# A new operation order between the second feed-forward chunk and the attention loop, with each normalization in four separate parts

## What was changed

Nothing is computed otherwise: the same instructions run on each engine. What changes is the order of TensorE, ScalarE and VectorE between the second feed-forward chunk and the loop over `STEPS`. GpSimd's order stays. `normalize(u)` becomes four calls `normalize_part(u, q)`, of 128, 256, 384 and 512 columns; the first also makes the reciprocals, and the last alone signals `s_norm`, for which `turn_probs(u, 0)` waits. In the stretch, other VectorE work now stands between these parts. The loop itself still calls all four together.

```diff
@@ -1022,71 +1022,71 @@
 
                 down_tile(0, 1, HT - 1, 0)
                 down_tile(0, 1, HT - 1, 1)
+                scores(3, 0)
                 turn_probs(0, 0)
+                down_tile(0, 1, HT - 1, 2)
                 turn_probs(0, 1)
-                scores(3, 0)
+                down_tile(0, 1, HT - 1, 3)
                 turn_probs(0, 2)
-                down_tile(0, 1, HT - 1, 2)
-                down_tile(0, 1, HT - 1, 3)
                 turn_probs(1, 0)
+                turn_probs(1, 1)
+                turn_latent_x(4)
+                turn_probs(1, 2)
...
                 scores(6, 0)
                 scores(6, 1)
+                turn_probs(5, 0)
+                turn_probs(5, 1)
                 scores(6, 2)
                 scores(7, 0)
+                scores(7, 1)
                 query_tile(5, 0)
+                turn_probs(5, 2)
+                scores(7, 2)
                 query_tile(5, 1)
-                scores(7, 1)
-                scores(7, 2)
                 values(2)
                 scores(8, 0)
                 scores(8, 1)
                 turn_probs(6, 0)
                 scores(8, 2)
                 turn_probs(6, 1)
+                turn_probs(6, 2)
                 absorb(3)
                 value_weights(1)
-                turn_probs(6, 2)
                 for u in STEPS:
                     for n in range(3):
                         if u < UNITS:
@@ -1340,72 +1340,72 @@
...
+                exponentials(6, 0)
+                values_hi(1)
                 probs_turned(5, 0)
-                queries_hi(3, 1)
-                swapped(4, 0)
-                swapped(4, 1)
+                exponentials(6, 1)
                 probs_turned(5, 1)
-                probs_turned(5, 2)
-                values_hi(1)
-                exponentials(6, 0)
-                exponentials(6, 1)
-                queries_hi(4, 0)
                 exponentials(6, 2)
                 exponentials(7, 0)
+                probs_turned(5, 2)
+                queries_hi(4, 0)
+                exponentials(7, 1)
+                swapped(5, 0)
+                exponentials(7, 2)
                 queries_hi(4, 1)
-                swapped(5, 0)
-                exponentials(7, 1)
                 swapped(5, 1)
-                exponentials(7, 2)
                 probs_turned(6, 0)
                 exponentials(8, 0)
+                values_hi(2)
                 exponentials(8, 1)
-                values_hi(2)
+                absorbed(3)
                 exponentials(8, 2)
                 value_weights(1)
-                absorbed(3)
+                probs_turned(6, 1)
                 queries_hi(5, 0)
-                probs_turned(6, 1)
                 probs_turned(6, 2)
                 queries_hi(5, 1)
                 for u in STEPS:
@@ -1690,15 +1690,20 @@
                                                          low[:, u % 4, q:q + 1])
                 ins.then_inc(s_mx, 1)
 
+            def normalize_part(u, q):
+                if q == 0:
+                    dve.wait_ge(s_exp, 4 * (u + 1))
+                    nc.vector.reciprocal(recip[:, u % 4], sums[:, u % 4]).then_inc(s_rcp, 1)
+                    dve.wait_ge(s_rcp, u + 1)
+                i, N = SCORE[q][2], (q + 1) * P
+                ins = nc.vector.tensor_scalar(PR[u % 4][:, i:i + N], PR[u % 4][:, i:i + N],
+                                              recip[:, u % 4, q:q + 1], None, ALU.mult)
+                if q == QT4 - 1:
+                    ins.then_inc(s_norm, 1)
+
             def normalize(u):
-                dve.wait_ge(s_exp, 4 * (u + 1))
-                nc.vector.reciprocal(recip[:, u % 4], sums[:, u % 4]).then_inc(s_rcp, 1)
-                dve.wait_ge(s_rcp, u + 1)
-                for q in range(4):
-                    i, N = SCORE[q][2], (q + 1) * P
-                    ins = nc.vector.tensor_scalar(PR[u % 4][:, i:i + N], PR[u % 4][:, i:i + N],
-                                                  recip[:, u % 4, q:q + 1], None, ALU.mult)
-                ins.then_inc(s_norm, 1)
+                for q in range(QT4):
+                    normalize_part(u, q)
 
             def values_lo(pb):
                 dve.wait_ge(s_othi, pb + 1)
@@ -1757,67 +1762,85 @@
...
                 row_max(5, 1)
-                row_max(5, 2)
-                normalize(4)
+                normalize_part(4, 0)
+                normalize_part(4, 1)
+                normalize_part(4, 2)
+                normalize_part(4, 3)
                 rotary(3, 0)
                 rotary(3, 1)
                 rotary_sines(3)
-                normalize(5)
+                row_max(5, 2)
                 value_weights(0)
+                normalize_part(5, 0)
+                normalize_part(5, 1)
+                normalize_part(5, 2)
+                normalize_part(5, 3)
                 row_max(6, 0)
+                row_max(6, 1)
                 rotary(4, 0)
                 rotary(4, 1)
                 rotary_sines(4)
-                row_max(6, 1)
                 row_max(6, 2)
+                row_max(7, 0)
                 values_lo(1)
-                row_max(7, 0)
+                normalize_part(6, 0)
                 row_max(7, 1)
-                normalize(6)
+                normalize_part(6, 1)
                 row_max(7, 2)
+                normalize_part(6, 2)
+                normalize_part(6, 3)
+                normalize_part(7, 0)
                 row_max(8, 0)
+                row_max(8, 1)
                 rotary(5, 0)
-                row_max(8, 1)
+                normalize_part(7, 1)
                 rotary(5, 1)
+                normalize_part(7, 2)
                 row_max(8, 2)
                 rotary_sines(5)
-                normalize(7)
+                normalize_part(7, 3)
+                absorbed(3)
                 values_lo(2)
                 value_weights(1)
-                absorbed(3)
                 for u in STEPS:
                     if u < UNITS:
                         row_max(u, 0)
```

More of the change, by code:

```diff
@@ L1024, in attention @@
                 down_tile(0, 1, HT - 1, 1)
+                scores(3, 0)
                 turn_probs(0, 0)
+                down_tile(0, 1, HT - 1, 2)
                 turn_probs(0, 1)
-                scores(3, 0)
+                down_tile(0, 1, HT - 1, 3)
                 turn_probs(0, 2)
-                down_tile(0, 1, HT - 1, 2)
-                down_tile(0, 1, HT - 1, 3)
                 turn_probs(1, 0)
+                turn_probs(1, 1)
+                turn_latent_x(4)
+                turn_probs(1, 2)
                 scores(3, 1)
+                turn_latent_x(5)
+                project(4)
+                project(5)
                 scores(3, 2)
[L1034 to L1038, removed]
                 turn_latent_x(6)
-                project(5)
                 turn_latent_x(7)
-                values(0)
+                turn_probs(2, 0)
+                turn_probs(2, 1)
                 turn_latents(4)
@@ L1046, in attention @@
                 project(7)
+                values(0)
+                turn_probs(2, 2)
                 scores(4, 0)
-                turn_probs(2, 0)
                 scores(4, 1)
-                turn_probs(2, 1)
-                turn_probs(2, 2)
                 turn_latents(6)
-                scores(4, 2)
-                scores(5, 0)
                 turn_latents(7)
                 turn_probs(3, 0)
+                scores(4, 2)
+                turn_probs(3, 1)
+                scores(5, 0)
+                turn_probs(3, 2)
                 scores(5, 1)
-                scores(5, 2)
-                turn_probs(3, 1)
-                turn_probs(3, 2)
                 query_tile(3, 0)
                 query_tile(3, 1)
-                values(1)
-                value_weights(0)
+                scores(5, 2)
                 turn_probs(4, 0)
                 turn_probs(4, 1)
+                value_weights(0)
                 query_tile(4, 0)
                 turn_probs(4, 2)
-                turn_probs(5, 0)
+                values(1)
                 query_tile(4, 1)
-                turn_probs(5, 1)
-                turn_probs(5, 2)
                 scores(6, 0)
                 scores(6, 1)
+                turn_probs(5, 0)
+                turn_probs(5, 1)
                 scores(6, 2)
                 scores(7, 0)
+                scores(7, 1)
                 query_tile(5, 0)
+                turn_probs(5, 2)
+                scores(7, 2)
                 query_tile(5, 1)
-                scores(7, 1)
-                scores(7, 2)
                 values(2)
@@ L1342, in attention @@
                 latent_inputs_hi(4)
+                latent_inputs_hi(5)
                 probs_turned(1, 1)
-                latent_inputs_hi(5)
                 probs_turned(1, 2)
@@ L1347, in attention @@
                 squares(4)
+                squares(5)
+                scaled(4)
                 latent_inputs_hi(6)
-                scaled(4)
```

(86 more changed lines are left out.)

## The program it belongs to

```python
x = x + 0.5 * ffn(layernorm(x))          # (2, 512, 512), hidden 1376, LoRA rank 16
x = x + attention(layernorm(x))          # 32 heads, causal, latent ranks 192 and 64
x = x + 0.5 * ffn(layernorm(x))

def ffn(x):
    gate, up = lora(x, gate_w, gate_a, gate_b), lora(x, up_w, up_a, up_b)
    return lora(silu(gate) * up, down_w, down_a, down_b)

def attention(x):
    q = rmsnorm(x @ Wq_a, q_a_ln_w) @ Wq_b                 # 128 plain + 64 rotary columns per head
    compressed, k_pe = split(x @ Wkv_a)                    # 64 and 64 columns
    k_nope, v = split(rmsnorm(compressed, kv_a_ln_w) @ Wkv_b)
    q_pe, k_pe = rope(q_pe), rope(k_pe)
    scores = concat(q_nope, q_pe) @ concat(k_nope, k_pe).T * 192 ** -0.5
    probs = softmax(where(causal, scores, min))
    return (probs @ v) @ Wo
```

## Baseline

| | us |
|---|---|
| median of 3 runs (lowest, highest) | 893.75 (893.71, 893.84) |
| the profiled execution's own time | 893.69 |
| span of its trace | 892.0 |
| TensorE busy | 878.3 (98%) |
| VectorE busy | 551.8 (62%) |
| ScalarE busy | 474.0 (53%) |
| GpSimd busy | 239.8 (27%) |

### Profiler output for the unedited kernel

The page is one execution under the profiler, slowest core; times in us unless marked ns, Lnnn a source line. Parts: engine busy times, 40 slices in busy tenths (PEclk is TensorE's granted clock), DMA queues, the critical chain, the costliest instruction groups (busy, mean ns, idle before and its releaser), DMA issues.

```text
span 892.0 us, 13405 instructions
## 1 busy us (share of the span) xinstructions
PE 878.3 (98%) x4791; PEld 709.3 (80%) x4791; DVE 551.8 (62%) x1474; ACT 474.0 (53%) x1188; POOL 239.8 (27%) x286
## 2 busy tenths in 40 slices
PE   8999999999999999999999999999999999999998
PEld 7788888888876778787878777777877788888886
DVE  7877563444798777777777777777776721232222
ACT  5332223334699788888888878888876200010000
POOL 3002122231215534534354434433340130000000
PEclk9999999999999999999999999999999999999999
DMA  9974411100101111001110111010015910000001
GB/s 304 356 309 176 178 30 51 57 1 2 70 5 58 38 48 48 30 19 49 48 48 1 48 48 48 4 46 27 28 55 226 428 70 1 1 30 18 1 1 47
DMA packets 17362, 68.09 MB, mean 76 GB/s; under 512 B 2128, under 2 KB 3808, under 8 KB 14480
## 3 DMA queue, kind: packets, MB, share of 16 engines
q1 hardware_dynamic: 16880, 66.35, 20.2%
q10 hardware_dynamic: 416, 0.89, 0.3%
HBM read 47.84 MB, written 19.40 MB: 75 GB/s over the span
## 4 chain that ended last, share of the span: by engine, by line
PE 91%; DVE 4%; ACT 3%; issue 1%; DMA 1%; POOL 0%; SPq 0%; ACTq 0%; POOLq 0%
PE bank L666 27%; PE bank L679 13%; PE bank L899 13%; PE bank L971 9%; PE bank L944 7%; PE bank L923 7%; PE bank L854 2%; PE bank L834 2%; PE bank L855 2%; PE bank L857 2%; PE bank L856 2%; PE bank L858 2%; PE bank L823 1%; PE bank L733 1%; PE bank L633 1%; DVE PR L1699 1%
## 5 line engine op out<-in xcount | busy, mean ns | idle before, releaser
L666 PE MATMUL bank<-XT,W 128*128 128x512 f32 x1056 | 251.1, 391 | 0.7 <-ACT XT L1120 0.6
L666 PEld LDWEIGHTS bank<-XT,W 128*128 128x128 f32 x1056 | 196.6, 188 | 41.5 <-issue 0.8
L1276 ACT ACTIVATE PR<-PR,low 128x512 f32<-128x512 f32 (+3 forms) x256 | 142.6, 558 | 55.7 <-DVE low L1688 55.2
L554 POOL TENSOR_TENSOR QF<-QF,SB 64x512 f32<-64x512 f32 x64 | 82.1, 1282 | 237.6 <-DVE SB L1672 235.1
L1146 ACT ACTIVATE S<-bank 128x512 f32<-128x512 f32 x44 | 26.3, 598 | 194.0 <-PE bank L666 194.0
L1688 DVE CUSTOM_DVE_ANT_0 PR<-bank,mask 128x512 f32<-128x512 f32 (+3 forms) x256 | 116.2, 486 | 21.1 <-PE bank L899 18.4
L1513 DVE TENSOR_TENSOR H<-bank,S 128x512 f32<-128x512 f32 x44 | 30.4, 690 | 149.6 <-PE bank L666 149.6
L679 PE MATMUL bank<-W,HH 128*128 128x512 f32 x352 | 109.8, 393 | 1.1 <-issue 1.1
L923 PE MATMUL bank<-ident,PR 128*128 128x128 f32 x640 | 101.3, 275 | 4.3 <-DVE PR L1699 4.0
L1287 ACT COPY PT<-bank 128x512 f32<-128x512 f32 (+1 forms) x192 | 93.6, 512 | 21.4 <-PE bank L923 20.7
L971 PE MATMUL bank<-WVO,OT 128*128 128x512 f32 x384 | 102.2, 403 | 0.0
(11 more groups left out here) (146 smaller groups left out, 1233.2 us busy)
## 6 DMA issues: line engine op xcount, KB each, us to landing
w_scratch<-W SPq DMA_DIRECT2D x11, 1536.0 KB, 5.5
W<-w_scratch SPq DMA_DIRECT2D x11, 1536.0 KB, 10.0
PV<-in_pair_v SPq DMA_DIRECT2D x16, 576.0 KB, 3.8
WF<-in_ffn_w SPq DMA_DIRECT2D x10, 768.0 KB, 12.7
PQ<-in_pair_q SPq DMA_DIRECT2D x16, 448.0 KB, 4.5
xres<-in_x SPq DMA_DIRECT2D x4, 256.0 KB, 5.7
xres<-in_x SPq DMA_DIRECT2D x1, 1024.0 KB, 15.8
out<-xres SPq DMA_DIRECT2D x1, 1024.0 KB, 4.2
```

The costliest lines, as they stand in the source:

```text
L554: nc.gpsimd.tensor_tensor(QF[r, h, :], QF[r, h, :], SB2[r, :], ALU.add).then_inc(s_qadd, 1)
L666: mm = pe.matmul(b[:], W[slot(j, n)][:, 2 * i + w, k * P:(k + 1) * P], XT[:, x, k, :], start=((k, w, x) == order[0]), stop=((k, w, x) == o ...
L1276: nc.scalar.activation(PR[u % 4][:, i:i + N], PR[u % 4][:, i:i + N], ACT.Exp, bias=low[:, u % 4, q:q + 1], scale=-1.0, accum_out=sums[:, u ...
```

## Timing with the edit

Change in run time: +0.22%.

The changed kernel takes 895.88 us (median of 12 runs, 895.54 to 896.78) where the kernel before takes 893.75 us (12 runs beside it). The ratio is 1.0022, 95% interval 1.0014 to 1.0030: slower by 2.1 us. The profiled execution took 895.89 us, its span is 894.2 us against 892.0 us.

What follows compares the result with a forecast made beforehand. TensorE was taken to bound the kernel nearly everywhere, losing some 6.3 us in the reordered stretch. Loop queries starting 1.9 to 2.8 us earlier gave 893.75 - 2.3 = 891.4 us, range 889.4 to 893.8 us.

Steps and rivals of the forecast that it cites:

- the 3.30 us wait of TensorE: Unit 7's normalization, slowed by GpSimd's query rotation: TensorE's 3.30 us wait should go, with not all reaching the end.
- the loop's first queries wait for GpSimd's weight split: Loop's first queries: GpSimd's split ended at 295.02 us, only 0.8 us before TensorE asked for it.
- when GpSimd ends: Pair 5's rotation and weight split: GpSimd ends about 1.1 us earlier, perhaps 2 us with rotation starting sooner.
- the 1.4 us that ScalarE had idled between 270 and 280 us: ScalarE before its query conversion: if it gains back this idle time, GpSimd ends about 1.1 us earlier.
- the clock: Reordered stretch: waits become shorter pieces; if none is long enough for the clock to fall, the 2.3 us gain stands.
- 0.8 us of slack: Before the loop's first queries: the time between GpSimd's weight split ending and TensorE asking for it.
- The way to the other side: Loop's first queries: wait moves there, some 3 us, clock loss 1.55 us, new wait 0.5 us: 893.9 us; slower 0.08.
- slow stretch of 1.55 us: After TensorE's 3.30 us wait: granted clock falls to a mean of 0.69 over 5 us, losing about 1.55 us.
- best case: Whole kernel: with GpSimd 3.5 us earlier and no slow stretch, 890.2 us.

## Looking back

### Why the prediction was wrong

The forecast was 891.4 us, faster, with a range of 889.4 to 893.8 us; measured were 895.88 us, slower by 2.1 us.

**The main cause of the outcome.** The weights of the loop's first query tile are ready 1.35 us later, and TensorE stands for them right ahead of the tiles. In the new order VectorE gives GpSimd the sines of pair block 5 about 1.05 us later (they start at 287.88 instead of 286.83 us). GpSimd's chain behind them is rotation, subtraction and then the split of those weights. It is also 0.3 us longer than before, and ends at 296.37 instead of 295.02 us. TensorE waits 3.40 us for it, then works on at half the clock. With the weight split moved ahead of the rotation and nothing else changed, the new order takes 891.32 us instead of 895.88.

Why the sines are later: the first rotary product ahead of them starts 1.14 us later. VectorE now takes more row maxima before it, until 285.65 us. The product also waits for a subtraction of GpSimd that ends at 285.70 us, since ScalarE's conversion of pair block 4's queries comes at 283.73 instead of 280.91 us. Behind the product, two parts of unit 7's normalization stand where row maxima stood. With the sines moved ahead of these parts and of the row maxima of scores (8, 2), the new order takes 893.10 us.

**What was right.** VectorE's normalization of unit 7 does collide with GpSimd, and the parts do take this away: its widest part takes 0.48 us instead of being one of four that took 4.38 us together, and the 3.30 us wait of TensorE becomes 0.78 us. The Trainium skill, "SBUF — State Buffer", section "Who interferes with whom", says that of a VectorE instruction such as a `tensor_scalar` in a two-port mode and a GpSimd instruction, whichever issues first holds the shared ports for its whole length and the other waits. The trace agrees: a 128-column part that started at 279.04 us, during an addition of GpSimd that ended at 280.11 us, took until 280.20 us, 1.16 us; one without GpSimd took 0.29 us. The prediction also saw that the loop's first queries wait for GpSimd's weight split, which was done only 0.8 us before TensorE asked for it.

**The step that failed first: when GpSimd ends.** The prediction had GpSimd's weight split end 1.1 to 2 us earlier. It took ScalarE's conversion of pair block 5's queries for what holds GpSimd, and the 1.4 us that ScalarE had idled between 270 and 280 us for a gain. ScalarE did fill that stretch (9.85 us busy instead of 8.61), but idled more between 280 and 290 us (9.08 instead of 9.85), and its conversion came 0.44 us later (290.13 instead of 289.69). It did not matter: GpSimd was still rotating until 291.46 us. What decided was the start of the rotation. I added up neither what the new VectorE order puts ahead of the sines nor what the later conversion of pair block 4's queries does to the first rotary product, and the split ended 1.35 us later. With both rotary products and the sines ahead of the two parts, the weights were done 1.46 us earlier (294.91 us), though the collision came back. Only then did ScalarE's conversion of pair block 5's queries hold GpSimd, for 0.52 us.

**The step that failed next: the clock.** The forecast held only if no wait was followed by half speed, and one was. Where it falls matters as much as that it falls. Before, it fell while TensorE worked towards the query tiles, whose weights were ready only 0.8 us ahead of it, so a faster TensorE would have won only that: six runs of the kernel before with a mean clock of 1.00 took 0.7 to 0.9 us less than the medians. Now it falls on the tiles themselves, behind the last wait: from their start to the next scores TensorE takes 3.94 us instead of 2.39. With 28 idle transposes in the wait these take 2.37 us, the clock stays at 1.00 and the kernel takes 894.30 us. So the clock costs 1.6 us now and cost 0.8 us before. The Trainium skill, "TensorE: Matmul & The Clock Gate", section "What's actually happening", says that the gate knows only half and full rate and that activity releases it. The windows here show 0.50 and 1.00, with means between them only where a window holds a change; and activity that computes nothing kept the full rate.

**The sum by the measured terms.** The forecast took 0.8 us of slack and 1.1 to 2 us of an earlier GpSimd off 893.75 us. By what the runs showed, the 0.8 us come off, 1.35 us are added for the later weights and 1.6 us for half speed on the tiles: 895.9 us, against 895.88 measured.

**The way to the other side.** The prediction named it rightly: the wait moves to the loop's first queries and the clock falls behind it. It priced this at 893.9 us, 2.0 us too low, and gave 0.08 to a slower kernel. That price comes out if the old wait of 3.30 us and its slow stretch of 1.55 us are taken off whole before the new ones are put on. But they ran beside GpSimd's chain, which was nearly as long, and only 0.8 us of them could be won. With unit 7's normalization in parts in the old order and nothing else, the tiles started at 295.89 us, as before (295.83), and the kernel took 895.30 us. With the weights moved alone the old order took 893.81 us; with both edits 892.81 us, and 891.39 us where the clock did not fall. Each chain hid the other. The prediction's best case has a like slip: with GpSimd 3.5 us earlier its own counting gives up to 4.3 us (3.5 + 0.8), which is the lower end of its range (889.4 us) and not 890.2 us.

**What stays open.** How much each earlier reordering of ScalarE and TensorE adds was not tried alone. Which of the two things that hold the first rotary product would bring more was not tried either; by the trace they end 0.05 us apart. But the new order with the weights first (891.32 us) and the old order with the two edits, where the clock did not fall (891.39 us), leave nothing else for the new order to explain. Why the same kernel keeps its clock in some runs and not in others is not shown.

### What to carry to other kernels

Before a wait is counted as a gain, find what the engine waits for next and when that is ready: the gain is the shorter of the wait and the slack to the next chain. Here a wait of 3.30 us, with a slow stretch behind it, was worth at most 0.8 us, until one move on GpSimd freed the other chain, and that move was worth nothing by itself. Work that keeps one engine from colliding is not free when it is placed ahead of the operation that releases another engine (in the old order this alone gave 895.30 us); release the longest chain first, even at the price of a collision.

### What was not expected of the hardware

Half-speed stretches of like length cost 0.8 us ahead of the loop's first query tiles and 1.6 us on them: what the clock costs depends on the slack behind it. One wait of 3.3 to 3.4 us was followed by half speed in the profiled run of both the kernel before and the one after. Shorter waits did not settle it. With the sines early in the new order, where the profiled run waited 1.44 and 1.84 us, the clock stayed at 1.00 in seven of ten runs. In the old order with both edits, where the profiled run waited 2.54 us once, it did so in three of ten; six of the others took 1.2 to 1.7 us more.

The releaser that the profile names can be a neighbour. In that run with the sines early, TensorE's 1.44 us before unit 7's transposes are put down to ScalarE's copy, but the last part of the normalization ended at 290.63 us (287.57 + 3.06) and the transposes began at 290.68. And "issue", of which the page says that the engine waited for nothing shown, was a wait for GpSimd in the changed kernel: TensorE went on 0.11 us after the weight split.
